# A second attention's entry reordered: high part of K first, head 0's last maxima at once, head 1's maxima inside head 0, and the norms' small operations on VectorE

**Profile.** One profiled execution on the slowest core, in us unless ns is written; L12 is line 12 of the kernel. 1 busy time (PEld: TensorE's weight loads), 2 busy tenths in 40 slices (PEclk: granted clock), 3 DMA queues, 4 the chain that ended last, 5 costly groups with the idle time before them and its releaser, 6 DMA issues. The chain is left out here.

```text
span 1078.6 us, 17199 instructions; the slowest of 8 cores (1074.5 to 1078.6 us)
## 1 busy us (share of the span) xinstructions
PE 947.0 (88%) x5806; PEld 412.1 (38%) x5806; DVE 781.6 (72%) x1381; ACT 684.5 (63%) x1181; POOL 552.6 (51%) x618
## 2 busy tenths in 40 slices
PE   5979899899989999899899999898978669999947
PEld 2434333333433334333333344343433226656523
DVE  4696678888878888888778644666438858888656
ACT  5856466666666666666666766455545349999924
POOL 4988433433443335334343446455544328888834
PEclk9999999999989999999999999999989969999969
DMA  9500100010000000000000000000000000000000
GB/s 242 133 1 1 30 1 1 2 30 1 1 10 22 1 1 23 8 1 2 1 1 2 1 1 1 1 1 1 1 0 1 1 1 2 2 2 2 2 1 10
DMA packets 20006, 14.57 MB, mean 14 GB/s; under 512 B 5040, under 2 KB 17232, under 8 KB 19920
## 3 DMA queue, kind: packets, MB, share of 16 engines
q1 hardware_dynamic: 19920, 13.48, 4.8%
HBM read 10.06 MB, written 0.26 MB: 10 GB/s over the span
## 5 line engine op out<-in xcount | busy, mean ns | idle before, releaser
L741 POOL TENSOR_TENSOR HL<-H,HH 128x512 f16<-128x512 f32 x256 | 301.4, 1179 | 379.2 <-ACT HH L711 376.8
L711 ACT CAST HH<-H 128x512 f16<-128x512 f32 x256 | 156.7, 612 | 14.4 <-DVE H L807 14.2
L1604 DVE TENSOR_REDUCE MX<-PS 128x2 f32<-128x1024 f32 x128 | 155.7, 1217 | 13.6 <-PE PS L1586 13.6
L704 ACT ACTIVATE SG<-PS 128x512 f32<-128x512 f32 x150 | 89.5, 597 | 110.0 <-PE PS L350 109.4
L1597 ACT ACTIVATE P<-PS 128x1024 f32<-128x1024 f32 x128 | 131.3, 1026 | 40.4 <-PE PS L1580 39.6
L799 DVE SCALAR_TENSOR_TENSOR SG<-SG,PS 128x512 f32<-128x512 f32 x150 | 102.7, 685 | 66.8 <-ACT SG L704 65.3
L807 DVE SCALAR_TENSOR_TENSOR H<-SG,PS 128x512 f32<-128x512 f32 x106 | 72.4, 683 | 99.1 <-PE PS L350 72.9
L1417 POOL TENSOR_TENSOR PL<-P,PH 128x512 f16<-128x512 f32 x109 | 125.4, 1174 | 30.9 <-ACT PH L1395 28.9
L701 ACT ACTIVATE SG<-PS 128x512 f32<-128x512 f32 x106 | 63.1, 595 | 81.8 <-PE PS L350 81.3
L811 DVE TENSOR_TENSOR H<-SG,PS 128x512 f32<-128x512 f32 x150 | 103.0, 687 | 5.2
L348 PE MATMUL PS<-XTH,WG 128*128 128x512 f16 x256 | 98.7, 386 | 9.1 <-issue 3.9
(11 more groups left out here) (255 smaller groups left out, 1850.2 us busy)
## 6 DMA issues: line engine op xcount, KB each, us to landing
WST<-in_L_ffn_Wg SPq DMA_DIRECT2D x8, 256.0 KB, 5.5
WST<-in_L_ffn_Wu SPq DMA_DIRECT2D x8, 256.0 KB, 5.5
WST<-in_L_ffn_Wd SPq DMA_DIRECT2D x8, 256.0 KB, 6.8
KR<-KQ SPq DMA_DIRECT2D x48, 32.0 KB, 1.9
QA<-KQ SPq DMA_DIRECT2D x48, 32.0 KB, 1.9
X<-in_L_attn_x SPq DMA_DIRECT2D x4, 256.0 KB, 7.1
RMD<-in_L_ffn_down_proj SPq DMA_DIRECT2D x1, 512.0 KB, 8.9
RWQ<-in_L_attn_Wq SPq DMA_DIRECT2D x1, 256.0 KB, 3.8
```

What stands on the lines that cost most here:

```text
L704: nc.scalar.activation(SG[:, n % 2, :], PS[:, ffn_bank(n, 0), :], ACT.Tanh, scale=0.5)\
L711: nc.scalar.copy(HH[:, m % 4, :], H32[:, m % 4, :]).then_inc(s["hi"], 1)
L741: nc.gpsimd.tensor_tensor(HL[:, m % 4, :], H32[:, m % 4, :], HH[:, m % 4, :], ALU.subtract).then_inc(s["h"], 1)
L1604: nc.vector.reduce_max(MX0[:, u % 2, i, 2 * pair:2 * pair + 2], PS[:, M0_BANK:M0_BANK + 2, :], AX.X)\
```

**Old kernel.**

- median of the timed runs: 1080.79 us
- the profiled execution's own time: 1080.57 us
- its span on the slowest core: 1078.6 us (others from 1074.5)
- granted TensorE clock, mean: 0.964 to 0.975 of full speed
- busy share PE / DVE / ACT / POOL: 88% / 72% / 63% / 51%
- first to last matmul of scores of the second attention (L1334): 880.8 to 1028.6 us

**Reference program.**

```python
x = L0_attn_x                                   # (2, 2048, 128)
x = x + 0.5 * ffn0(layernorm(x))                # 8 dense experts, silu(x Wg) * (x Wu) @ Wd
x = x + attn0(layernorm(x), w_qkv, b_qkv, w_o, b_o)   # 16 heads of 8, 4 strided groups
x = x + 0.5 * ffn0(layernorm(x))
x = x + 0.5 * moe1(x)                           # 16 experts, top 2, clipped GLU
x = x + attn1(layernorm(x), Wq, Wkv, Wo, norm_w, norm_b, out_norm_w, out_norm_b)
x = x + 0.5 * moe1(x)

# attn1: one K and one V for all 8 heads of 64
xn = layer_norm(x, norm_w, norm_b)
q, (k, v) = xn @ Wq, split(xn @ Wkv)            # k, v: (2048, 64)
sim = einsum('bhid,bjd->bhij', q * 64 ** -0.5, k)
out = einsum('bhij,bjd->bhid', softmax(sim), v) @ Wo
out = layer_norm(out, out_norm_w, out_norm_b)
```

**Modification.** The last group's norm is applied by VectorE and not by ScalarE, which meanwhile runs a dummy exponential. The last group's K goes into the MoE's free output bank; its third matmul alone waits for the low part of the activations. Once ScalarE has copied the high part of K, head 0's last four maxima follow, with V's projection between them, then head 0's row of maxima; the low part of K and V come behind. Of the 24 early maxima 13 stay (head 0's 12 and one of head 1), and head 1's other 15 are spread over head 0's steps 0 to 9 (before, 4 of head 1's stood in steps 6 to 9). In every norm VectorE, not GpSimd, prepares the variance and the negated mean.

```diff
@@ -251,7 +251,7 @@
 
         def by_act(p, g):
 
-            return p in (1, 2, 3, 4) or (p == 0 and g > 0)
+            return p in (1, 2, 3) or (p == 0 and g > 0) or (p == 4 and g < NG - 1)
 
...
@@ -267,28 +270,29 @@
             for i in range(TG):
                 nc.vector.bn_stats(m.bst[:, i, :], X[:, ds(g * TG + i, 1), :]).then_inc(m.sem["stats"], 1)
             v.wait_ge(m.sem["stats"], (r + 1) * TG)
-            if r:
-                v.wait_ge(m.sem["rstd"], r)
             carry_v()
             for i in range(TG):
                 nc.vector.bn_aggr(m.mv[:, i, :], m.bst[:, i, :]).then_inc(m.sem["agg"], 1)
+            v.wait_ge(m.sem["agg"], (r + 1) * TG)
+            if r:
+                v.wait_ge(m.sem["rstd"], r)
+            if p == 4:
+
+                nc.vector.tensor_scalar(m.ve[:, :], m.mv[:, :, 1], 1.0 + EPS, EPS * EPS, ALU.mult, ALU.add)\
+                    .then_inc(m.sem["var"], 1)
+            else:
+                nc.vector.tensor_scalar(m.ve[:, :], m.mv[:, :, 1], EPS, None, ALU.add).then_inc(m.sem["var"], 1)
+            if by_act(p, g):
+                if nf_act(p, g):
+                    v.wait_ge(m.sem["off"], nf_act(p, g))
+                nc.vector.tensor_scalar(m.neg[:, :], m.mv[:, :, 0], -1.0, None, ALU.mult).then_inc(m.sem["var"], 1)
 
         def norm_rstd(pool, p, g):
 
             r, m = nf(p, g), chain(p)
-            pool.wait_ge(m.sem["agg"], (r + 1) * TG)
+            pool.wait_ge(m.sem["var"], var_count(p, g))
             if r:
                 pool.wait_ge(m.sem["xn"], r * TG)
-            carry_pool()
-            if p == 4:
-
-                nc.gpsimd.tensor_scalar(m.ve[:, :], m.mv[:, :, 1], 1.0 + EPS, EPS * EPS, ALU.mult, ALU.add)\
-                    .then_inc(m.sem["var"], 1)
-            else:
-                nc.gpsimd.tensor_scalar(m.ve[:, :], m.mv[:, :, 1], EPS, None, ALU.add).then_inc(m.sem["var"], 1)
-            if by_act(p, g):
-                nc.gpsimd.tensor_scalar(m.neg[:, :], m.mv[:, :, 0], -1.0, None, ALU.mult).then_inc(m.sem["var"], 1)
-            pool.wait_ge(m.sem["var"], var_count(p, g))
             nc.gpsimd.tensor_tensor(m.rs[:, :], m.ve[:, :], NHALF[:, :], ALU.pow).then_inc(m.sem["rstd"], 1)
             if by_act(p, g):
...
@@ -1074,17 +1078,19 @@
             if gi is not None:
                 route_keep(a, s, gi, 0)
             gi = moe_closing(r, span, "apply")
-            if gi is not None:
+            if gi is not None and by_act(4, gi):
                 norm_scale(a, 4, gi)
+            if gi == NG - 1:
+                nc.scalar.activation(SPARE[2][:, :], SPARE[2][:, :], ACT.Exp, scale=0.0)
...
@@ -1142,16 +1148,18 @@
                 v.wait_ge(s["x"], gi + 1)
                 carry_v()
                 norm_stats(v, 4, gi)
+            if moe_closing(r, span, "apply") == NG - 1:
+                norm_apply(v, 4, NG - 1)
...
@@ -1175,28 +1183,30 @@
 
         EARLY = 2
         early_q = {(28 + u, 1): u for u in range(EARLY)}
-        early_list = [(u, kc * TG + i) for kc in range(NG - 2) for u in range(EARLY) for i in range(TG)]
-        early_list += [(u, (NG - 2) * TG + i) for u in range(EARLY) for i in range(TG)]
-
-
-        early_count = {(35, 0): 2, (35, 1): 2, (36, 0): 2, (36, 1): 2, (38, 1): 4, (39, 1): 4, (40, 1): 3, (41, 1): 3,
-                       (42, 1): 2}
+        early_list = [(0, pos) for pos in range((NG - 1) * TG)] + [(1, 0)]
+
+
+        early_count = {(35, 0): 2, (35, 1): 1, (36, 0): 1, (36, 1): 2, (38, 1): 2, (39, 1): 3, (40, 1): 2}
         early_m, taken = {}, 0
         for at, count in early_count.items():
             early_m[at] = early_list[taken:taken + count]
             taken += count
-        order = early_list + [(u, t) for u in range(HEADS) for t in range(USTEPS) if (u, t) not in early_list]
+        entry_m = [(0, pos) for pos in range((NG - 1) * TG, USTEPS)]
+        second_m = [(1, pos) for pos in range(USTEPS) if (1, pos) not in early_list]
+        second_n = [0, 0, 1, 2, 2, 3, 4, 4, 5, 6, 6, 7, 8, 8, 9]
+        maxima_at = {}
+        for at, n in zip(second_m, second_n, strict=True):
+            maxima_at.setdefault(n, []).append(at)
+        for u in range(2, HEADS):
+            for pos in range(USTEPS):
+                maxima_at[u * USTEPS + pos - MLEAD] = [(u, pos)]
+        order = early_list + entry_m + [at for n in sorted(maxima_at) for at in maxima_at[n]]
         m_index = {at: t for t, at in enumerate(order)}
 
...
@@ -1230,10 +1240,72 @@
             else:
                 eng.wait_ge(s["plv"], made(step, "sub", "dve"))
 
-        def att1_ready(eng):
-
-            normed(eng, 4, NG - 1)
-            eng.wait_ge(kv_s["free"], 2 * NG)
+        LAST_K, LAST_V = 2 * NG - 1, 2 * NG
+
+        def entry_pe(pe, s, kv):
+            g, norm = NG - 1, chain(4).sem
+            pe.wait_ge(moe_s["yt"], NG)
+            pe.wait_ge(norm["xthi"], NG)
+            w, x, bank = [t[:, :, :].rearrange("p r d -> p (r d)") for t in WK1], xt(4, g), PS[:, MY_BANK, :]
+            nc.tensor.matmul(bank, w[0], x[0], start=True, stop=False)
+            nc.tensor.matmul(bank, w[1], x[0], start=False, stop=False)
+            normed(pe, 4, g)
+            nc.tensor.matmul(bank, w[0], x[1], start=False, stop=True).then_inc(kv["proj"], 1)
+            pe.wait_ge(kv["hi"], LAST_K)
+            for u, pos in entry_m[:2]:
+                maximum_pe(pe, s, u, pos)
+            for i in range(TG):
+                last = split3(PS[:, C_BANK, i * D1:(i + 1) * D1], xt_tile(4, g, i), [w[:, :] for w in WV1])
+            last.then_inc(kv["proj"], 1)
+            for u, pos in entry_m[2:]:
+                maximum_pe(pe, s, u, pos)
+            mrow_pe(pe, s, 0)
+            pe.wait_ge(kv["free"], LAST_K)
+
+        def entry_act(a, s, kv):
+            g = NG - 1
+            a.wait_ge(kv["proj"], LAST_K)
+            nc.scalar.copy(KA[:, ds(g * GT, GT)], PS[:, MY_BANK, :]).then_inc(kv["hi"], 1)
+            a.wait_ge(kv["proj"], LAST_V)
+            nc.scalar.copy(V1[:, ds(g * TG, TG), D1:2 * D1],
+                           PS[:, C_BANK, 0:TG * D1].rearrange("p (t d) -> p t d", d=D1)).then_inc(kv["hi"], 1)
+
+        def entry_dve(v, s, kv):
+            g = NG - 1
+            for u, pos in entry_m:
+                maximum_dve(v, s, u, pos)
+            mrow_dve(v, s, 0)
+            v.wait_ge(kv["hi"], LAST_K)
+            nc.vector.tensor_tensor(KB[0:64, ds(g * GT, GT)], PS[0:64, MY_BANK, :], KA[0:64, ds(g * GT, GT)],
+                                    ALU.subtract).then_inc(kv["free"], 1)
+            mrow_keep(v, s, 0)
+            v.wait_ge(kv["hi"], LAST_V)
+            nc.vector.tensor_tensor(V1[:, ds(g * TG, TG), 0:D1],
+                                    PS[:, C_BANK, 0:TG * D1].rearrange("p (t d) -> p t d", d=D1),
+                                    V1[:, ds(g * TG, TG), D1:2 * D1], ALU.subtract).then_inc(kv["free"], 1)
+
+        def mrow_dve(v, s, u):
+
+            v.wait_ge(s["mx"], max(m_index[u, t] for t in range(USTEPS)) + 1)
+            if u:
...
+            v.wait_ge(s["mr"], u + 1)
+            nc.vector.tensor_scalar(MT1[:, :, 0], MR[:, :], -1.0 / MSC, None, ALU.mult).then_inc(s["nm"], 1)
+
+        def mrow_pe(pe, s, u):
+
+            pe.wait_ge(s["nm"], u + 1)
+            for i in range(TG):
+                last = nc.tensor.matmul(PS[64:96, A_BANK, i * P:(i + 1) * P], MT1[:, i, :], ID16[:, :],
+                                        start=True, stop=True)
+            last.then_inc(s["mt"], 1)
+
...
+        def mrow_keep(v, s, u):
+
+            v.wait_ge(s["mt"], u + 1)
+            nc.vector.tensor_copy(QB[64:96, u % 4, :], PS[64:96, A_BANK, :]).then_inc(s["mrow"], 1)
...
@@ -1296,30 +1368,24 @@
                 maximum_dve(v, s, u, pos)
 
         def att1_pe(pe, s):
-            att1_ready(pe)
+            entry_pe(pe, s, kv_s)
 
             pe.wait_ge(c["one"], 4)
-            for n in range(-2 * USTEPS, (HEADS + 2) * USTEPS):
+            for n in range((HEADS + 2) * USTEPS):
                 uu, st = divmod(n, USTEPS)
                 if st == A1["q_pe"] and query_at(uu) is not None:
 
-                    if uu >= -1:
-                        pe.wait_ge(s["qlo"], uu + 2)
-                    if uu >= 0:
-                        pe.wait_ge(s["mrow"], uu + 1)
+                    pe.wait_ge(s["qlo"], uu + 2)
+                    pe.wait_ge(s["mrow"], uu + 1)
                     query_pe(pe, s, uu + 2, A_BANK)
...
-                if maximum_at(n):
-                    maximum_pe(pe, s, *maximum_at(n))
-                if st == A1["m_pe"] and 0 <= uu + 1 < HEADS:
-
-                    pe.wait_ge(s["nm"], uu + 2)
+                for u, pos in maxima_at.get(n, ()):
+                    maximum_pe(pe, s, u, pos)
...
+                    mrow_pe(pe, s, uu + 1)
...
@@ -1337,6 +1403,8 @@
                     vu, vst = unit_step(n - AVLAG)
                     step = n - AVLAG
                     split_wait(pe, s, step)
+                    if step == 0:
```

(62 more changed lines are left out.)

**Effect.** Change in run time: -1.1%.

The changed kernel takes 1069.43 us (median of 20 runs) against 1081.39 us for the kernel before: ratio 0.9893, 95% interval 0.9877 to 0.9909, so 1.1% or about 12 us faster. Runs in which the cores of one die ran at a lower clock and took over 1.5% longer are left out of the ratios, and the one such run of the kernel without the dummy exponential out of its time.

What follows compares the result with a forecast made beforehand. The prediction took one chain of dependences, not an engine's load, to bound the kernel at the attention's entry. Its terms, 5 + 1.3 + 2 + 2 - 1.5 = 8.8 us saved, gave 1072 us, between 1067 and 1079.

Steps and rivals of the forecast that it cites:

- Which chain bounds the entry: Attention's entry: VectorE, TensorE and ScalarE hand work on for 11.8 us from the activations' low part to the maxima row's copy.
- Five us saved in the entry: Entry, low part to row of maxima: 6 to 7 of 11.8 us stay on the chain, about 5 go.
- The low part of the activations 2 us earlier: Ahead of the entry: fewer early maxima queued and the norm applied by VectorE bring it forward by an estimated 2 us.
- The table load moved into idle time, 1.3 us: Before the first exponential: the 1.28 us table load moves into idle time, saving 1.3 us.
- The norms, 2 us: Every norm: GpSimd's 0.95 us before the power becomes about 0.5 on VectorE; four to six exposed chains, 2 us in all.
- Head 0 would lose 1.5 us to the eleven maxima more: Head 0: 11 more maxima, 7.5 us of VectorE, nearly fill it, with TensorE near its limit; 1.5 us lost.
- The feared way to end slower: Entry and head 0: TensorE's clock stays low, maxima hold up scores; 12 us or more, about 1084 us; slower by over 2%: 0.02.

**Why the prediction was right, and where its sum was not.**

The main cause of the 12.0 us is that 11 of head 1's row maxima no longer stand ahead of the attention's entry. Put back there, with all the rest of the change kept, they cost 7.1 us (1076.55 against 1069.43); moved alone in the kernel before, they brought 5.2 (1076.2 against 1081.39). The norms' small jobs are the second part: alone they brought 4.1 us (1077.81 against 1081.9, ratio 0.9950 to 0.9973), a part of it from a small GpSimd operation that is dropped and not moved. The order inside the entry is the smallest: undone, it costs 1.5 us (1070.9, the median of three runs). The parts don't add up singly, because the order is worth something only once the queue ahead of it is short: with 24 early maxima the stretch from the high part of the activations to the row of maxima took 13.25 us in the new order and 12.91 in the old one.

Point by point:

- Which chain bounds the entry. The prediction said a chain of dependences through VectorE, TensorE and ScalarE, not an engine's load. It held: busy times hardly changed, while the stretch from the high part of the activations to the row of maxima fell from 13.74 to 8.11 us.
- Five us saved in the entry. The size was right (5.6 measured), in part by luck. The prediction laid it to what leaves the chain, K's low part and V's jobs above all, and to four of head 1's maxima with them; the weights were the other way round. With the low parts of K and V first again, 1.7 us came back in this stretch; with head 1's maxima ahead of it again, 5.1. There the high part of the activations lay ready for 5.2 us while TensorE's queue held matmuls whose banks VectorE had yet to free. The Trainium skill, page "PSUM — Partial Sum Buffer", section "Engine vs sequencer instructions", says that the queues of ScalarE, VectorE and GpSimd are strictly first in, first out, and that TensorE's matmuls start in program order; the trace agrees, with K's product, ready at 864.2, starting at 869.4 behind those matmuls.
- The low part of the activations 2 us earlier. It held in size: 0.88 us up to the last residual add and 0.85 from there to the high part, 1.7 together. Of the two reasons given, one carries it: with the maxima alone moved in the kernel before, these two stages were 2.1 us shorter, so the norm applied by VectorE added nothing to that here. It was not run alone.
- The table load moved into idle time, 1.3 us. The size held, 2.48 to 1.16 us between the row and the first exponential. The means did not matter: without the dummy exponential the load ran by itself behind the copy of V and was over 3 us before the scores came. The Trainium skill, page "ScalarE: Activation LUTs", section "What ACT_TABLE_LOAD costs", gives about 1283 ns for the load and about 1380 ns for a drain on top of it at every switch of tables. The trace has the 1283 ns and does not show the drain: in the kernel before, the exponential started at 882.80, 0.01 us behind the end of the load, and the stretch lost 1.3 us and not 2.7. How much of the 1.3 us arrives at the end of head 0 is open. The kernel with the low parts first and the one with the maxima alone moved have the same maxima and the same order in the entry; the first is 1.4 us shorter from the row to the first exponential, but its head 0 is 0.9 us longer (24.62 against 23.71). They differ in the norms too, so the load alone is not isolated.
- The norms, 2 us. Mis-sized: 4.1 us measured for this part alone. The single norm was about right (0.95 us between aggregation and power before, 0.35 after, so 0.6 each where about 0.5 was taken). Of the 4.1 us the stages from the second FFN's end on show 2.9, with 0.76 of it in head 0, a part of which is TensorE's clock and not the norms' jobs; where ahead of that the rest arises the profiles don't tell, as their marks scatter by 1 to 2 us there. Counting four to six exposed norms was the weak step.
- Head 0 would lose 1.5 us to the eleven maxima more. The price was right and the balance wrong. Head 0 took 23.75 us with 4 maxima of head 1 in it and 25.41 with 15, otherwise the same kernel: 1.7 us. But against the kernel before (25.32) it lost only 0.1, because head 0 was slow there for another reason, TensorE's clock. The prediction read the granted clock of 0.83 there as a limit, and not as a loss that could go.

Busy time by stretches of 4 us on core 0 of the kernel before, whose first exponential is at 880.3 (stretch, its length, PE, PEld, DVE, ACT and POOL busy, the granted clock, the DMA share and GB/s; a clock of 0.50 is 1.2 GHz, 1.00 is 2.4):

```profile
872.00:876.00 4.00, 2.33 (x4) 0.42 (x4) 3.62 (x6) 0.00 (x0) 1.26 (x1) 0.50 0.00 0
876.00:880.00 4.00, 2.74 (x10) 1.10 (x11) 1.04 (x4) 0.99 (x1) 0.00 (x0) 0.50 0.00 0
880.00:884.00 4.00, 3.40 (x8) 0.53 (x7) 0.00 (x0) 3.84 (x9) 2.54 (x3) 0.50 0.00 0
884.00:888.00 4.00, 3.56 (x17) 1.50 (x16) 2.27 (x3) 3.13 (x7) 3.70 (x4) 0.50 0.01 4
888.00:892.00 4.00, 4.00 (x35) 2.46 (x34) 1.90 (x3) 2.98 (x6) 1.68 (x2) 0.73 0.00 0
```

The same view of core 0 of the changed kernel, whose first exponential is at 871.9:

```profile
864.00:868.00 4.00, 3.32 (x18) 1.23 (x17) 2.81 (x5) 0.96 (x2) 1.27 (x1) 0.50 0.00 0
868.00:872.00 4.00, 2.71 (x10) 0.77 (x10) 3.78 (x9) 0.10 (x1) 0.00 (x0) 0.50 0.00 0
872.00:876.00 4.00, 3.86 (x12) 1.30 (x11) 2.13 (x4) 2.48 (x5) 2.31 (x2) 0.67 0.00 0
876.00:880.00 4.00, 3.21 (x21) 1.19 (x20) 3.96 (x8) 4.00 (x9) 2.94 (x3) 1.00 0.02 4
```

Before, the clock stayed at 1.2 GHz to about 890 (0.73 in the last stretch is 2.4 GHz for 46% of it), 10 us into head 0; after, to about 874.6, under 3 us into it. With the same 4 maxima of head 1 in it, head 0 took 25.32 us in the kernel before and 23.75 in the changed kernel with the old schedule, where core 0's clock was back 5 us behind the first exponential. The two differ in the entry's order as well. The changed kernel with the old schedule shows the clock's part between its own cores. On six of them the clock was back about 5 us behind the first exponential, and head 0 took 23.7 us. On core 7 it was back 8.5 us behind it, and head 0 took 25.1; on core 4, where it came back in between but fell again until 8.7 us behind it, 24.8. Core 3 of this kernel (first exponential at 878.0) and then core 7 (at 879.8):

```profile
880.00:884.00 4.00, 3.16 (x9) 0.67 (x8) 1.42 (x2) 3.08 (x8) 2.96 (x4) 0.64 0.00 0
884.00:888.00 4.00, 4.00 (x45) 2.73 (x44) 2.70 (x5) 4.00 (x10) 4.00 (x4) 1.00 0.02 4
...
880.00:884.00 4.00, 3.68 (x10) 1.09 (x9) 0.00 (x0) 3.08 (x7) 2.34 (x3) 0.50 0.00 0
884.00:888.00 4.00, 3.56 (x15) 1.42 (x15) 2.04 (x3) 3.38 (x7) 3.68 (x4) 0.50 0.02 4
```

So up to 1.4 us in head 0 go with the clock alone, in the same kernel and the same execution. Why the clock came back sooner in the changed kernel was not tried.

- The feared way to end slower. The prediction gave 12 us or more for maxima that hold up the scores through two banks in a slow head 0. The mechanism exists: with the 15 maxima three to a step in steps 0 to 4, the exponentials came 1.8 us apart and the kernel took 1074.89 us, 5.5 more. Spread at three in two steps, the reductions fit into VectorE's room, and the clock came back sooner, not later.

The forecast, 1072 us, missed by 2.6 us: a sum of 8.8 us against 12.0 measured, with the norms 2 us short and head 0's balance 1.4 us too dark. The measured terms are not independent: the norms' part alone also shortened the stretch up to the row of maxima by 0.8 us, and the terms as measured add up to 12.7.

**What to carry to other kernels.**

Work done early in idle room is free only as long as nothing urgent stands behind it in the same queue: look for the critical group's first matmul and see whether it waits for its data or for what the queue holds in front. Move such work behind the start, at a density that the consumer can take (three in two steps cost 1.7 us here, three in each step another 4, for head 0). Reordering inside a chain pays only after its queue is clear, so try the two together.

**What the runs showed of the hardware that was not expected.**

- An automatic table load (1.28 us) does not always wait for its activation's data: in the kernel before it started behind the arrival of the scores, in the changed kernel without a dummy exponential over 4 us ahead of it (868.12 against 872.41), right behind ScalarE's operation before. Before, three waits in a row stood ahead of the first exponential, and in the changed kernel a single one; whether that makes the difference was not tried.
- TensorE's clock fell to 1.2 GHz in the entry of every kernel, and the point of its return differed between cores of one execution. In the kernel with the norms alone changed, the core where it stayed low longest took 25.3 us for head 0 and six others 24.3. In the changed kernel with 24 early maxima it was 25.1 on the core with the latest return and 23.7 on six others. What sets the point of return was not tried.
